# Order of the last steps: sums, products and transposes of two images in the tail

## The edit

GpSimd adds both halves of the first image one after the other, ahead of the second image's sums. TensorE opens the tiles after the first product of the second scan. After the last product it runs transposes of half 0, row products 0, transposes of half 1, row products 1, and then both groups of own tiles. VectorE copies the second half of the first image before its own tiles, and SyncE issues the stores in that order. No instruction is added or removed.

```diff
@@ sync @@
             store(0)
+            store(1)
             sp.wait_ge(tiles_copied[0], 1)
             sp.dma_start(*tiles_to_store(0)).then_inc(stored, 16)
-            store(1)
             sp.wait_ge(stored, 16 * 4)
@@ tensor @@
             for p in range(len(PIECES[1])):
                 scan_product(1, p)
-            pe.wait_ge(averaged2, 1)
-            open_tiles(0)
-            pe.wait_ge(scan_add[0], len(PIECES[0]))
-            open_tiles(1)
+                if p == 0:
+                    pe.wait_ge(averaged2, 1)
+                    open_tiles(0)
+                    pe.wait_ge(scan_add[0], len(PIECES[0]))
+                    open_tiles(1)
+            out_transposes(0)
             out_rows(0)
+            out_transposes(1)
+            out_rows(1)
             out_own(0)
-            out_transposes(0)
-            out_rows(1)
             out_own(1)
-            out_transposes(1)
@@ vector @@
             add_down(*LINE_CHUNKS[-1])
             add_lines(*LINE_CHUNKS[-1])
+            out_copy(1)
             tiles_copy()
-            out_copy(1)
@@ gpsimd @@
             finish(0)
+            finish(1)
             add_down(1, 0)
             add_down(1, 1)
             pool.wait_ge(down_pool[1], 2)
             pool.wait_ge(line_terms[1], 1)
             add_lines(1, weighed_lines[:, 1], *LINE_CHUNKS[0])
-            finish(1)
```

## The program it belongs to

```python
x = x + attention(gn(x))   # 8 heads, 3x3 local windows, softmax, output projection
x = x + scans(gn(x))       # gn: group norm over 32 groups of 3 channels
# scans: h_t = h_{t-1} @ A + Bv * x_t ;  y_t = Cv * h_t + (Dv + res_scale) * x_t
# along columns, along rows, and along the two diagonals of each 32x32x96 image;
# the result of each is added at its own tokens: y_h + y_v + diag_map + anti_map
```

## Baseline

| | |
|---|---|
| time, median of 3 runs | 111.09 us (110.92 to 122.32) |
| time of the profiled execution | 111.01 us |
| its span on the slowest core | 109.1 us |
| busy in the span | PE 92%, DVE 66%, ACT 57%, POOL 40% |
| last product of the second scan starts | 100.92 us |
| last sum of that scan on VectorE | 101.45 us, takes 0.36 us |
| `open_tiles` on PE | 101.25 to 101.84 us |
| PE idle before the second product of the second scan (93.41 us) | 0.41 us |
| last `out_rows` / `out_own` on PE in the chain of waits | 0.83 us / 0.48 us |
| last copies out of PSUM: ACT L930 / DVE L1124 | 105.25 us, 0.49 us / 105.58 us, 0.56 us |
| the four stores issued | 104.45, 104.87 (SP), 105.77 (ACT), 106.16 us (SP) |
| median from issue to landing of a store | 2.6 us |

### One profiled run, no edit

The page is one execution under the profiler, slowest core; times in us unless marked ns, Lnnn a source line. Parts: engine busy times, 40 slices in busy tenths (PEclk is TensorE's granted clock), DMA queues, the critical chain, the costliest instruction groups (busy, mean ns, idle before and its releaser), DMA issues.

```text
span 109.1 us, 4019 instructions; the slowest of 8 cores (108.4 to 109.1 us)
## 1 busy us (share of the span) xinstructions
PE 100.6 (92%) x1629; PEld 81.2 (74%) x1629; DVE 71.6 (66%) x183; ACT 62.5 (57%) x129; POOL 43.7 (40%) x60
## 2 busy tenths in 40 slices
PE   6999999999999979999999999999988999799860
PEld 6788776778788867867977878485967789469750
DVE  0454934836779669666665749787646778789950
ACT  5053389487762736878477668837363474972230
POOL 8941095903031456320303067530423045283810
PEclk9999999999999999999999999999999999999996
DMA  2742202423420033000440144221300000000045
GB/s 71 167 111 65 90 0 66 142 53 84 131 66 9 15 97 109 2 6 0 116 126 12 22 107 124 53 62 52 91 8 0 9 3 0 0 3 0 6 128 160
DMA packets 11042, 6.45 MB, mean 59 GB/s; under 512 B 2372, under 2 KB 10791, under 8 KB 11024
## 3 DMA queue, kind: packets, MB, share of 16 engines
q1 hardware_dynamic: 10064, 5.71, 19.2%
q10 hardware_dynamic: 960, 0.49, 1.8%
HBM read 1.36 MB, written 0.79 MB: 20 GB/s over the span
## 4 chain that ended last, share of the span: by engine, by line
PE 64%; DMA 10%; ACT 8%; SPq 5%; DVE 5%; issue 4%; POOL 1%; POOLq 0%; ACTq 0%; DVEq 0%
PE v_ps L528 8%; PE op_ps L552 7%; PE qt_ps L515 7%; DMA v_sb<-v_tok 6%; PE score_ps L505 5%; PE scan_ps L656 5%; PE job_ps L598 5%; SPq L470 5%; PE pt_ps L539 4%; DMA by_token<-in_x 4%; PE op_ps L576 4%; ACT state L889 3%; PE score_ps L656 3%; PE scan_ps L598 2%; PE qt_ps L562 2%
## 5 line engine op out<-in xcount | busy, mean ns | idle before, releaser
L1252 POOL TENSOR_TENSOR probs<-probs,mx 128x480 f32<-128x480 f32 (+1 forms) x17 | 16.0, 944 | 46.9 <-DVE mx L1023 46.9
L1010 DVE TENSOR_TENSOR probs<-score_ps,fixed_in 128x480 f32<-128x480 f32 (+1 forms) x17 | 10.6, 622 | 8.0 <-PE score_ps L505 8.0
L844 ACT ACTIVATE v_tok<-v_ps 120x512 f32<-120x512 f32 (+1 forms) x12 | 7.2, 597 | 9.7 <-PE v_ps L528 8.1
L528 PE MATMUL v_ps<-weights,xw 99*120 99x256 f32 (+1 forms) x48 | 12.6, 385 | 0.0
L835 ACT ACTIVATE q_sb<-qt_ps 128x256 f32<-128x256 f32 x16 | 6.1, 383 | 10.0 <-PE qt_ps L515 9.9
L515 PE MATMUL qt_ps<-xp,weights 99*128 99x128 f32 x64 | 11.0, 294 | 0.0
L1023 DVE TENSOR_REDUCE mx<-probs 128x8 f32<-128x480 f32 (+1 forms) x17 | 10.6, 622 | 0.5
L830 ACT ACTIVATE probs<-probs 128x480 f32<-128x480 f32 (+1 forms) x17 | 9.8, 576 | 1.8 <-POOL probs L1252 1.8
L505 PE MATMUL score_ps<-k_bd,q_sb 64*32 64x120 f32 x512 | 10.4, 270 | 0.1
L552 PE MATMUL op_ps<-v_sb,pt_sb 128*32 128x66 f32 x480 | 10.1, 224 | 0.4 <-DVE x L1043 0.2
L552 PEld LDWEIGHTS op_ps<-v_sb,pt_sb 128*32 128x32 f32 x480 | 7.7, 108 | 3.6 <-issue 3.1
(11 more groups left out here) (151 smaller groups left out, 202.4 us busy)
## 6 DMA issues: line engine op xcount, KB each, us to landing
v_sb<-v_tok SPq DMA_DIRECT2D x24, 123.8 KB, 2.6
v_sb<-v_tok SPq DMA_DIRECT2D x8, 82.5 KB
out<-by_token SPq DMA_DIRECT2D x3, 192.0 KB, 2.6
by_token<-in_x SPq DMA_DIRECT2D x1, 384.0 KB, 3.1
v_sb<-v_tok SPq DMA_DIRECT2D x8, 41.2 KB
weights<-in_weights SPq DMA_DIRECT2D x1, 198.0 KB
by_token<-in_x ACTq DMA_DIRECT2D x1, 192.0 KB, 3.1
by_token<-in_x SPq DMA_DIRECT2D x1, 192.0 KB, 4.2
```

What stands on the lines that cost most here:

```text
L528: done = nc.tensor.matmul(dst, xw[:, g % 2, 2 * pair + t, 0:KC * (r1 - r0)], wv.rearrange("c (j e d) -> c e j d", e=2, d=depth), start=Tru ...
L1010: nc.vector.tensor_tensor(by_bank(probs[:, s % 2, heads_of(g), 0:NK], g), scores_of(g), by_bank(mask[:, heads_of(g)], g), ALU.add)\
L1252: nc.gpsimd.tensor_tensor(scores, scores, mx[:, s % 2, heads_of(g)].unsqueeze(2).broadcast_to(list(scores.shape)), ALU.subtract)\
```

## On the chip

The edit hardly moved the run time (-0.32%).

The changed kernel takes 110.83 us (median of 16 runs), the kernel before 111.21 us (median of its 16 runs beside it). The ratio is 0.9968, with a 95% interval of 0.9954 to 0.9982: 0.36 us less (0.0032 x 111.21; 0.20 to 0.51 us), where 0.7 us less were forecast. The time lies just inside the forecast range of 109.8 to 110.9 us, but the gain is about half of the one forecast. The profiled execution took 110.82 us, and its span is 108.9 us on the slowest core.

A forecast was written before the change was run, and what follows sets the result against it. After the second scan TensorE was taken to set the end. Savings of 0.33 (transposes), 0.26 (GpSimd wait) and 0.07 us (last copy) sum to 0.66 us, taking 111.0 to 110.3 us, range 109.8 to 110.9 us.

The forecast's parts named there:

- TensorE sets the end: After the second scan, from 101.8 us: the chain of waits runs through TensorE's row products, own tiles and transposes to the last store.
- the transposes of the first half: On TensorE: the transposes of half 0 move ahead of the last scan sum and leave the final path, saving 0.33 us.
- The opening products: On TensorE: they move to 93 us, where it idles 0.41 us before its second scan product.
- the 0.26 us wait for GpSimd: Before the own tiles: the wait goes, since 1.2 us of transposes and row products now stand before them, saving 0.26 us.
- the last copy becomes the shorter one of ScalarE: At the end: ScalarE's copy of 0.49 us replaces VectorE's of 0.56 us, saving 0.07 us.
- the moved half sum: On GpSimd: the second half sum, 1.28 us, fits the idle 1.90 us before 100.35 us, ends near 99.7 and delays nothing.
- The path to a slower kernel: In the second scan: the moved half sum stretches a VectorE operation by 1.32 less some 0.3 us, giving 111.4 us.
- the stores' crowding: At the last two stores: two others going out earlier may take 0.1 to 0.3 us of crowding away; none was counted.

## Afterwards

### Why the forecast had the way right and the size wrong

The main cause of the outcome: TensorE's new order brought the last store's issue 0.72 us forward (from 4.29 to 3.57 us after the first row product, means of 8 cores), and 0.26 us of that were given back, because the two stores of 384-byte pieces are now the last two, issued 0.26 us apart, and crowd each other (from the issue to the end of the span 3.27 us, before 3.01 us). What is left, 0.46 us in the trace, shows as 0.36 us in the times (0.20 to 0.51 us).

- That TensorE sets the end and that the transposes of the first half can be hidden in its wait for the last scan sum: right. With only the opening products and these transposes moved, the last issue came 0.32 us sooner, for a forecast of 0.33 us. The opening products, which made room for them by moving ahead, delayed no scan product: the second starts 0.86 us after the first, against 0.85 us before.
- That the 0.26 us wait for GpSimd goes away and the last copy becomes the shorter one of ScalarE: right. Forecast for all of it was 0.66 us, measured 0.72 us. The rest is the own tiles, which took 0.55 us in the chain behind their wait and take 0.48 us without it.
- That the moved half sum fits into GpSimd's idle 1.90 us and stretches no scan sum: right. A sum beside it took 0.29 us, as before, and the whole second scan took 9.26 us, for 9.25 us before. The path to a slower kernel by such a stretch, given at 111.4 us (its terms 111.0 + 1.0 - 0.66 make 111.34), didn't open.
- That the stores' crowding could only become less, by 0.1 to 0.3 us (a size that no row of the kernel before showed), and may be left out of the sum: wrong, and this is the step that failed. The forecast looked at how many stores were left for the end, and not at which two: it took the time behind the last issue as fixed. It grew by 0.26 us. With the pieces of these stores made 1,536 bytes long in the changed kernel (its tokens then land at wrong places), the issue stayed at 3.58 us and the end came 2.57 us behind it, and the kernel took 110.17 us. With the short pieces kept, but the two issues 1.1 us apart, the end came 2.62 us behind it, and the kernel took 110.12 us, 0.9892 of the kernel before (0.9848 to 0.9935). So in the changed kernel neither the short pieces alone nor two close stores alone cost it, but both together do, some 0.65 to 0.70 us. Since ScalarE issued the last store in both of these too, it isn't its queue either.
- The kernel before was not free of it. With long pieces there, the end came 2.53 instead of 3.01 us behind the issue, and it took 110.80 us. There the last store had long pieces itself, with one of short pieces issued 0.39 us and another 1.3 us ahead of it; so a store of long pieces is held up too. The change made 0.48 us of crowding into 0.70 us (3.27 - 2.57).

The packet records in the traces tell where the 0.7 us lie. The last store is ScalarE's in all three kernels of the table; the times count from its issue, in us, and are means of 8 cores:

| kernel | first data of the last store | its last data | its landing |
|---|---|---|---|
| changed | 1.31 | 2.12 | 2.87 |
| with pieces of 1,536 bytes | 1.05 | 1.74 | 2.19 |
| with the issues 1.1 us apart | 0.93 | 1.74 | 2.24 |

In the changed kernel the last data come 0.38 us later than in either of the others, and the landing comes another 0.25 to 0.30 us later behind them (0.75 us after the last data, against 0.45 and 0.50 us). The first part is for the most a later start: where the two issues are close, the last store's data start only 0.2 us before the other's end (at 1.51 us in the changed kernel, at 1.24 us with long pieces). From first to last, its own data take 0.82 us, for 0.81 us with the issues apart and 0.69 us with long pieces. Why the landing lags further behind the last data stays open.

The Trainium skill, "DMA: Bandwidth & Descriptors", section "Specifications", has 512 bytes as the least transfer for the full rate; the trace agrees, with 273 to 337 GB/s in pieces of 384 bytes and 333 to 410 GB/s in pieces of 1,536. The same page, section "Queues, rings and completion order", says that a semaphore's increment lands only after every earlier write from that DMA engine, across its queues. By this a store pays for the other queue's store ahead of it. That fits the store of long pieces behind one of short pieces (2.62 us to land, and 2.13 us once both were long, means of 8 cores), but no run here shows it by itself.

The profiled execution of the changed kernel reached its first row product 0.2 us later than that of the kernel before (means 101.75 and 101.53 us). The change has no instruction that early to explain it: the products of the first image's group statistics, at 6 to 7 us, already started 0.27 us later (means 6.72 and 6.45 us), and from the second image's averaging to the first row product both slowest cores took 11.85 us. So the tails are compared from the first row product on.

### What to carry to other kernels

When a reordering brings the last issue forward, price the time behind it anew: look at which stores run together at the end, how far apart they are issued and how long their contiguous pieces are. Here a swap of two groups of products, which moved neither TensorE's end nor the last issue, put 1.1 us between the two stores of short pieces and was worth more than the whole change. Compare such tails from a mark that both kernels share, as differences of 0.2 us at the start otherwise hide in the span.

### What the runs showed of the hardware that was not expected

- Two stores of 192 KB in 384-byte pieces, 0.26 us apart on two queues, took 2.5 and 2.9 us to land; 1.1 us apart the last took 2.2 us, and with 1,536-byte pieces, 0.26 us apart, 2.3 us. The span ended 0.38 to 0.39 us after the last landing, whichever store it was.
- VectorE's diagonal sum of 96x16 elements, with both tensors in SBUF, took 1.32 us when it started with GpSimd's half sum of 1.28 us, and ended 0.04 us after it. In the changed kernel both diagonal sums together took 0.43 us: one of 0.28 us, which started with a line addition of GpSimd of 0.23 us and again ended 0.04 us after it, and one of 0.23 us with nothing beside it. The two together took 1.51 to 1.53 us on each of the 8 cores in all three kernels that have the half sum there, and 0.43 to 0.44 us on each in all three that have not. The scan sums, which read one tensor from PSUM, took 0.29 us beside the same half sum. The Trainium skill, "GPSIMD Engine Reference", section "Specifications", says that GpSimd's SBUF interfaces are shared with VectorE, with contention for VectorE instructions that have two SBUF inputs; the 1.32 us agree, and so do the 0.29 us.

The two diagonal sums in the kernel before, and in the changed kernel (ns min/median/max of the two):

```profile
L1114 DVE SCALAR_TENSOR_TENSOR own<-state,vecs,own x2: 271/798/1325, 102.7 to 102.9; 96x16 f32<-96x16 f32 x2
```

```profile
L1115 DVE SCALAR_TENSOR_TENSOR own<-state,vecs,own x2: 232/255/278, 103.0 to 103.2; 96x16 f32<-96x16 f32 x2
```
